# Routing tables of a mixture-of-experts stage spread over the shared expert's blocks, with a third row buffer

**Profile.** How to read it: one execution, slowest core, us unless ns; L and a number is a source line. 1 busy time by engine, 2 the same in 40 slices (tenths; PEclk the granted TensorE clock), 3 DMA queues, 4 the chain that set the end, 5 groups by cost and what they waited for, 6 DMA issues and landing times.

```text
span 770.2 us, 13963 instructions
## 1 busy us (share of the span) xinstructions
PE 668.7 (87%) x4136; PEld 327.3 (43%) x4136; DVE 400.5 (52%) x1439; ACT 357.2 (46%) x672; POOL 434.8 (56%) x640
## 2 busy tenths in 40 slices
PE   3378989999999999988899895889999999999992
PEld 1235545555555555554445343433333333333330
DVE  3488788888888888762224367333222222222220
ACT  3237666666666666555323110124444444444441
POOL 2567688788777777656310000115775767757752
PEclk9579899999999999998999997999999999999997
DMA  9723334433333343211396920434555655564520
GB/s 335 204 77 93 100 99 114 114 106 101 98 104 107 107 113 114 80 31 37 109 420 233 418 88 27 139 108 83 111 125 108 142 133 114 111 135 78 88 40 1
DMA packets 64473, 95.18 MB, mean 124 GB/s; under 512 B 18064, under 2 KB 42768, under 8 KB 62224
## 3 DMA queue, kind: packets, MB, share of 16 engines
q1 hardware_dynamic: 50048, 66.75, 27.8%
q0 software_dynamic: 9600, 18.89, 13.5%
q10 hardware_dynamic: 4752, 8.65, 3.3%
HBM read 50.99 MB, written 19.14 MB: 91 GB/s over the span
## 4 chain that ended last, share of the span: by engine, by line
PE 72%; DVE 13%; issue 5%; DMA 5%; POOL 2%; SPq 1%; ACT 1%; ACTq 0%; DVEq 0%; POOLq 0%
PE bank L757 18%; PE bank L788 9%; PE bank L585 6%; PE bank L555 5%; PE bank L571 4%; DVE bank L1140 4%; PE bank L635 4%; PE bank L737 3%; PE bank L744 3%; PE bank L776 3%; PE bank L721 2%; PE bank L612 2%; PE bank L768 2%; DMA rows<-xn_rows 2%; PE bank L597 2%
## 5 line engine op out<-in xcount | busy, mean ns | idle before, releaser
L1140 DVE CUSTOM_DVE_ANT_0 bank<-bank,cb 128x192 f32<-128x192 f32 (+1 forms) x512 | 186.9, 415 | 53.2 <-PE bank L555 51.7
L927 ACT ACTIVATE wgu<-bank 128x384 f32<-128x384 f32 (+1 forms) x256 | 125.3, 544 | 57.6 <-PE bank L571 57.0
L757 PE MATMUL bank<-wgu,rowsT 128*64 x320 | 145.9, 598 | 2.8 <-DVE X L1394 2.3
L759 PE MATMUL bank<-X,rowsT 128*64 128x512 f32 x320 | 145.9, 598 | 0.0
L1379 DVE TENSOR_TENSOR act_in<-act_in,bank 128x256 f32<-128x256 f32 x56 | 23.6, 421 | 216.0 <-ACT act_in L1029 215.9
L555 PE MATMUL bank<-wgu 96*128 96x192 bf16 (+1 forms) x512 | 95.6, 272 | 21.3 <-DMA wgu<-wgu 11.7
L441 POOL TENSOR_SCALAR_AFFINE_SELECT wgu<-wgu 128x512 f32<-128x512 f32 (+1 forms) x128 | 74.5, 582 | 66.6 <-ACT wgu L927 66.2
L492 POOL DMA_INDIRECT rows<-xn_rows,gather_i x40 | 42.9, 1074 | 112.1 <-PE bank L737 93.4
L508 POOL DMA_INDIRECT out<-y_out,scatter_i x40 | 62.3, 1558 | 38.2 <-issue 22.0
L571 PE MATMUL bank<-wgu 99*128 99x192 bf16 (+1 forms) x512 | 73.8, 266 | 11.5 <-DMA wgu<-wgu 6.7
L508 POOL DMA_INDIRECT out<-y_out,scatter x40 | 61.9, 1548 | 37.0 <-DMA out<-y_out,scatter_i 17.3
(11 more groups left out here) (173 smaller groups left out, 1053.8 us busy)
## 6 DMA issues: line engine op xcount, KB each, us to landing
wgu<-wgu SPq DMA_DIRECT2D x192, 128.0 KB, 2.5
wgu<-w_gu SPq DMA_DIRECT2D x16, 1024.0 KB, 11.6
X<-w_d SPq DMA_DIRECT2D x16, 512.0 KB, 3.9
out<-y_out ACTq DMA_DIRECT2D x17, 256.0 KB, 3.6
wgu<-ctx SPq DMA_DIRECT2D x16, 256.0 KB, 3.1
xn_rows<-xn SPq DMA_DIRECT2D x16, 256.0 KB, 2.4
rows<-xn_rows ACTq DMA_DIRECT2D x16, 256.0 KB, 2.8
X<-x SPq DMA_DIRECT2D x1, 3072.0 KB, 15.3
```

What stands on the lines that cost most here:

```text
L757: mm(gb[k.buf][0:GROUP, :], rowsT[:, k.buf, c, 0:GROUP], wgu[:, bass.ds(e * 2048 + 512 * c, 512)], start=(c == 0), stop=(c == 3))
L759: last = mm(gb[k.buf][GROUP:P, :], rowsT[:, k.buf, c, GROUP:P], gu_half[:, k.buf, 512 * c:512 * c + 512], start=(c == 0), stop=(c == 3))
L927: nc.scalar.activation(probs[j % 4][:, 2 * half:2 * half + 2, 0:w], s2[half][:].rearrange("p (j c) -> p j c", j=2)[:, :, 0:w], ACT.Exp, sc ...
L1140: last = v.tensor_tensor_reduce(o, o, cb[:, B_MASK + off:B_MASK + off + w], 1.0, MASKED * 2.0, ALU.add, ALU.max, rowmaxes[n % 2][:, h + i, ...
```

**Starting point.**

| what | value |
|---|---|
| median of 3 runs | 771.68 us (771.51 to 775.23) |
| the profiled execution | 771.9 us, span 770.2 us |
| PE busy | 668.7 us (87%) |
| DVE busy | 400.5 us (52%) |
| ACT busy | 357.2 us (46%) |
| POOL busy | 434.8 us (56%) |

**Task.**

```python
x = x + xattn(layernorm(x), ctx)     # 16 sequences, 128 channels x 512, 8 heads, band of 64
# then, with xt = layernorm(x), 2048 rows of 512:
logits = xt @ Wr.T + bias            # 16 experts
probs = softmax(logits)
topk_val, topk_idx = top_k(probs, 2)
w = topk_val / (sum(topk_val) + 1e-9)
g = einsum("th,ehi->tei", xt, Wg); u = einsum("th,ehi->tei", xt, Wu)   # inner size 256
y = einsum("tei,eih->teh", silu(g) * u, Wd)
routed = einsum("tke,tk,teh->th", one_hot(topk_idx), w, y)
shared = silu(xt @ sWg) * (xt @ sWu) @ sWd
x = x + routed + shared
```

**Modification.** VectorE's routing is cut into named pieces, each set between the activation product and the result of a shared block or behind them. The ranks and the counts are written to different columns of one bank in one step of TensorE, which takes away two round trips; the two matmuls by zeros that opened and closed the table are gone. Each chunk of the table follows one shared block. Rows have three buffers for shared and routed blocks alike, and a load is issued a block earlier. The expert table's scratch moves to other columns of X. The last shared down stands ahead of the first routed gate/up.

```diff
-        before = scratch[:, 0:SLOTS * EXPERTS]...
+        before = X[:, 4:7, :].rearrange("p a t -> p (a t)")[:, 0:SLOTS * EXPERTS]...
@@ tensor
-            def ranks():
+            def ranks_and_counts():
                 pe.wait_ge(member_ready, 1)
...
+                for t in range(SEQS):
+                    last = mm(rb[:, AT_COUNT:AT_TABLE], ones, member[:, t, :], start=(t == 0), stop=(t == SEQS - 1))
                 last.then_inc(rank_mm, 1)
-            def counts():
-                pe.wait_ge(ranks_read, 1)
...
-                pe.wait_ge(counts_read, 1)
-                mm(rb[:, 0:TABLE], ones, cb[:, B_ZERO:B_ZERO + TABLE], start=True,
-                   stop=False).then_inc(table_mm, 1)
...
-            for k in range(DRAINED, 9):
-                pe_step(Turn(k, 0, 2))
-            ranks()
-            pe_step(Turn(9, 0, 2))
-            counts()
-            for k in range(10, 12):
-                pe_step(Turn(k, 0, 2))
-            chunk(0)
-            chunk(1)
-            pe_step(Turn(12, 0, 2))
-            chunk(2)
-            chunk(3)
-            tables()
-            for k in range(13, 16):
-                pe_step(Turn(k, 0, 2))
-            turn_act(Turn(15, 0, 2))
-            turn_rows(Turn(17, 0, 2), False)
+            pe_step(Turn(DRAINED, 0, 2))
+            pe_step(Turn(DRAINED + 1, 0, 2))
+            ranks_and_counts()
+            pe_step(Turn(DRAINED + 2, 0, 2))
+            pe_step(Turn(DRAINED + 3, 0, 2))
+            chunk(0)
+            pe_step(Turn(DRAINED + 4, 0, 2))
+            chunk(1)
+            pe_step(Turn(DRAINED + 5, 0, 2))
+            chunk(2)
+            pe_step(Turn(DRAINED + 6, 0, 2))
+            chunk(3)
+            for k in range(DRAINED + 7, SEQS):
+                pe_step(Turn(k, 0, 2))
+            turn_act(Turn(SEQS - 1, 0, 2))
+            turn_rows(Turn(SEQS + 1, 0, 2), False)
+            down(Turn(SEQS - 1, 0, 2))
@@ scalar
             def load_rows(k):
-                after(act, t_mm, k.n - 1)
-                act.dma_start(rows[:, k.buf, :], ...).then_inc(rows_in[k.buf], 16)
+                after(act, t_mm, k.n - 2)
+                act.dma_start(rows[:, k.n % 3, :], ...).then_inc(rows_in[k.n % 3], 16)
...
                 if load:
-                    load_rows(k.plus(2))
+                    load_rows(k.plus(3))
@@ vector
-            routing_choice()
-            result(Turn(DRAINED - 1, 0, 2))
-            for k in range(DRAINED + 1, 9):
-                step_experts(Turn(k, 0, 2))
-            copy_ranks()
-            step_experts(Turn(9, 0, 2))
-            copy_counts()
-            routing_gates()
-            routing_slots()
-            step_experts(Turn(10, 0, 2))
-            routing_blocks()
-            routing_chunk(0)
-            step_experts(Turn(11, 0, 2))
-            routing_chunk(1)
-            routing_chunk(2)
-            step_experts(Turn(12, 0, 2))
-            routing_chunk(3)
-            routing_tables()
...
+            softmax()
+            choice(0)
+            activate(Turn(DRAINED, 0, 2))
+            without_first()
+            result(Turn(DRAINED - 1, 0, 2))
+            choice(1)
+            members()
+            activate(Turn(DRAINED + 1, 0, 2))
+            routing_gates()
+            result(Turn(DRAINED, 0, 2))
+            copy_ranks_and_counts()
+            expert_starts()
+            activate(Turn(DRAINED + 2, 0, 2))
+            result(Turn(DRAINED + 1, 0, 2))
+            slots()
+            routing_chunk(0)
+            activate(Turn(DRAINED + 3, 0, 2))
+            result(Turn(DRAINED + 2, 0, 2))
+            routing_chunk(1)
+            activate(Turn(DRAINED + 4, 0, 2))
+            result(Turn(DRAINED + 3, 0, 2))
+            routing_chunk(2)
+            group_experts()
+            activate(Turn(DRAINED + 5, 0, 2))
+            result(Turn(DRAINED + 4, 0, 2))
+            routing_chunk(3)
+            activate(Turn(DRAINED + 6, 0, 2))
+            result(Turn(DRAINED + 5, 0, 2))
+            places_and_orders()
+            routing_tables()
+            activate(Turn(DRAINED + 7, 0, 2))
+            result(Turn(DRAINED + 6, 0, 2))
...
             result(Turn(SEQS - 1, 0, 2))
             dve.wait_ge(y_ready, SEQS)
             copy_half(Turn(SEQS + 1, 0, 2))
+            activate(Turn(SEQS, 0, 2))
             copy_half(Turn(SEQS + 2, 0, 2))
```

More of the change, by code:

```diff
@@ L62 @@
 TABLE = 5 * BLOCKS
+AT_COUNT = SEQS * EXPERTS
+AT_TABLE = AT_COUNT + EXPERTS
 class Turn:
@@ L215, in xattn_moe_kernel @@
         hot_col = scratch[:, 512:512 + 4 * TABLE].bitcast(BF16).rearrange("p (q g b) -> p q g b", q=8, g=5)
-        before = scratch[:, 0:SLOTS * EXPERTS].rearrange("p (b e) -> p b e", b=SLOTS)
+        before = X[:, 4:7, :].rearrange("p a t -> p (a t)")[:, 0:SLOTS * EXPERTS].rearrange("p (b e) -> p b e", b=SLOTS)
         table = scratch[:, 1500:1500 + TABLE]
@@ L231, in xattn_moe_kernel @@
         experts_in = sem("experts_in")
-        rows_in = [sem(f"rows_in{i}") for i in range(2)]
+        rows_in = [sem(f"rows_in{i}") for i in range(3)]
         wd_in, wd_copied = sem("wd_in"), sem("wd_copied")
@@ L265, in xattn_moe_kernel @@
         route, shifted, exp_done = sem("route"), sem("shifted"), sem("exp_done")
-        ranks_read, counts_read = sem("ranks_read"), sem("counts_read")
         half_ready = sem("half_ready")
@@ L487, in gather @@
             def gather(j):
[L488 to L491, removed]
+                held = (SEQS + j) % 3
+                pool.wait_ge(t_mm, SEQS + j - 2)
                 nc.gpsimd.indirect_dma_start(
-                    rows[:, j % 3, :], None, xn_rows[:, :],
+                    rows[:, held, :], None, xn_rows[:, :],
                     bass.IndirectOffsetOnAxis(ap=gather_i[:, j:j + 1], axis=0),
-                    bounds_check=TOKENS - 1, oob_is_err=True).then_inc(gathered[j % 3], 16)
+                    bounds_check=TOKENS - 1, oob_is_err=True).then_inc(gathered[held], 16)
             def add_group(j, g):
@@ L728, in turn_rows @@
             def turn_rows(k, shared):
+                held = k.n % 3
                 if shared:
-                    held = k.buf
-                    pe.wait_ge(rows_in[held], 16 * (k.round + 1))
+                    pe.wait_ge(rows_in[held], 16 * (k.n // 3 + 1))
                 else:
-                    held = (k.n - SEQS) % 3
                     pe.wait_ge(gathered[held], 16 * ((k.n - SEQS) // 3 + 1))
@@ L797, in ranks @@
                 m = member[:].rearrange("p n e -> p (n e)")
-                mm(rb[:, 0:256], tri, m, start=True, stop=False)
+                mm(rb[:, 0:AT_COUNT], tri, m, start=True, stop=False)
                 for t in range(SEQS - 1):
                     later = SEQS - 1 - t
-                    last = mm(rb[:, 16 * (t + 1):256].rearrange("p (n e) -> p n e", e=EXPERTS), ones,
-                              member[:, t:t + 1, :].to_broadcast([P, later, EXPERTS]),
-                              start=False, stop=(later == 1))
+                    mm(rb[:, 16 * (t + 1):256].rearrange("p (n e) -> p n e", e=EXPERTS), ones,
+                       member[:, t:t + 1, :].to_broadcast([P, later, EXPERTS]), start=False, stop=(later == 1))
+                for t in range(SEQS):
+                    last = mm(rb[:, AT_COUNT:AT_TABLE], ones, member[:, t, :], start=(t == 0), stop=(t == SEQS - 1))
                 last.then_inc(rank_mm, 1)
-            def counts():
-                ones = cb[:, B_ONES:B_ONES + P]
-                pe.wait_ge(ranks_read, 1)
-                for t in range(SEQS):
-                    last = mm(rb[:, 0:EXPERTS], ones, member[:, t, :], start=(t == 0), stop=(t == SEQS - 1))
-                last.then_inc(rank_mm, 1)
-                pe.wait_ge(counts_read, 1)
-                mm(rb[:, 0:TABLE], ones, cb[:, B_ZERO:B_ZERO + TABLE], start=True,
-                   stop=False).then_inc(table_mm, 1)
             def chunk(trip):
@@ L820, in chunk @@
                 for q in range(8):
-                    last = mm(rb[:, 0:TABLE], hot_row[:, q, :], hot_col[:, q, :, :].rearrange("p g b -> p (g b)"),
-                              start=False, stop=False)
+                    last = mm(rb[:, AT_TABLE:AT_TABLE + TABLE], hot_row[:, q, :], hot_col[:, q, :, :].rearrange("p g b -> p (g b)"),
+                              start=(trip == 0 and q == 0), stop=(trip == 3 and q == 7))
                 last.then_inc(table_mm, 1)
-            def tables():
-                mm(rb[:, 0:TABLE], cb[:, B_ONES:B_ONES + P], cb[:, B_ZERO:B_ZERO + TABLE], start=False,
-                   stop=True).then_inc(table_mm, 1)
             for U in range(FIRST_UNIT, LAST_UNIT + 1):
@@ L839, in routed_step @@
                 routed_gate_up(k, expert)
-                if k.n == SEQS:
-                    down(k.plus(-1))
-                else:
+                if k.n > SEQS:
                     routed_down(k.plus(-1), place)
@@ L970, in step @@
                 if U == DRAIN - 4:
-                    for k in range(2):
```

(88 more changed lines are left out.)

**Outcome.** Faster: a run takes 3.0% less time than it did.

The changed kernel takes 751.73 us (median of 4 runs, 745.17 to 752.36) against 773.45 us (771.51 to 775.85) for the kernel before: ratio 0.9696, 95% interval 0.9661 to 0.9732. The 773.45 us are from four runs; three of them gave the 771.68 us above. The profiled execution took 751.67 us, with a span of 749.6 us against 770.2 us.

The account below looks back on a forecast made before the run. TensorE sets the pace, held up by VectorE's routing chain. Idle 13.3 + 3.6 us, clock 5.5, counts 0.5, less 1.1 for the remaining wait, plus roughly 1 at routed blocks: about 22.9 us gained, 749 us predicted, range 744 to 757.

Parts of the forecast that it names:

- Waits for VectorE's products: Chunk matmuls: TensorE's three waits for VectorE's one-hot products, 13.3 us, fall to one of about 1 us before the first chunk.
- Waits for rows: Shared blocks: TensorE's two waits for a loaded block of rows, 3.6 us, both covered by the third row buffer.
- Lower clock behind the gaps: TensorE matmuls after waits: about 5.5 us of slower clock regained, 1.7 at the last gate/up, 0.7 each at two chunks.
- The round trip for counts: Routing counts: their round trip goes, a gain of 0.5 us.
- The first routed blocks: TensorE's 2.3 us wait for a weight copy becomes about 1.5 us for the activation; roughly 1 us gained.
- The way to 784 us: Shared blocks: VectorE's order delays products, TensorE waits 3.5 us in nearly all ten; 35 us lost against 23; slower 0.02.
- The routed stage simply starts earlier: Routed stage behind the changed part: TensorE-bound, it was to start earlier; no separate gain given.

**Why the prediction was right.**

The prediction was 749 us; 751.73 us were measured, inside 744 to 757. The forecast gain was 22.9 us (its terms add up to 22.8). The medians differ by 21.7 us, and in the traces the touched stretch, from the first gate/up of shared block 6 to the first gate/up of routed block 1, became 23.5 us shorter. The main cause is that TensorE no longer waits for VectorE's routing steps: its waits for the chunks' products fell from 13.3 us to 1.1 us, over half of the 23.5 us. The expert table is out of the way of the first chunk, and a whole shared block (5.8 us) runs while VectorE makes the next chunk's products (3.5 us).

- **Waits for VectorE's products, 13.3 us, down to about 1.1.** Measured 13.3 and 1.14 us. The two causes were separated. In the kernel before with only the expert table moved behind the last chunk the stretch fell by 6.8 us: the 6.1 us wait went and did not return. In the changed kernel with only the chunks paired again it grew by 8.8 us: two waits of 3.58 us came back.
- **Waits for rows, 3.6 us, both covered by the third buffer.** Both are gone, but this step had the reason for the second wrong: the buffer was not needed for it. With two buffers put back in the changed kernel only one wait of the matmuls returned (2.0 us), and the stretch grew by 3.9 us. The second load landed just in time because the ranks and counts now stand ahead of block 8's gate/up. Nor was the buffer enough by itself: alone in the kernel before it removed both waits, but TensorE then waited 1.5 us for a copy of ScalarE, which was held up by VectorE's late result of block 5. In the changed kernel that result stands ahead of the second top-one choice, and the wait is not there.
- **Lower clock behind the gaps, 5.5 us.** The matmuls that ran at the lower level before took about 5.5 us more than the same groups take at the upper one: 1.1 us in a down, 0.6, 0.8 and 1.7 us in three gate/ups and 0.7 us in each of two chunks. That it came out so closely is in part luck, as this is also the least certain term: two traces with the same three chunk waits (6.12, 3.58 and 3.58 us) differed by 1.8 us in the matmuls behind them. The Trainium skill, page "TensorE: Matmul & The Clock Gate", Part 1, names two states of the clock gate and says that activity releases it from the lower one. The traces agree in the levels: stretches at 0.50 and 1.00 of full speed, and a return to 1.00 once the matmuls went on.
- **The round trip for counts, 0.5 us.** The 0.48 us wait is gone in the trace; it was not tested alone.
- **The first routed blocks, about 1 us.** From block 15's gate/up to routed block 1's it went from 15.7 to 15.0 us, a gain of 0.7. The forecast had one wait of 1.5 us for the activation; the trace shows 0.99 us there and 0.97 us at the last down, which stands right behind its own turn and waits for ScalarE's copy.
- **The way to 784 us, in which each shared product is delayed behind a table step and TensorE waits 3.5 us in nearly every block.** It did not come: VectorE was 80% to 93% busy between 440 and 470 us, and TensorE waited once, for 1.14 us.
- **The routed stage simply starts earlier.** It does: 255.4 and 255.5 us remain behind the stretch.

Two small terms were not in the sum. TensorE's idle time in the stretch fell by 17.1 us (20.2 to 3.1); with the 5.5 us of clock that makes 22.6 of the 23.5. The two matmuls by zeros are 0.2 us. The other 0.7 us or so are ends of matmuls: the last two gate/up matmuls of a block take 1.02 us where TensorE waits behind them and 0.86 us up to the start of the next group where it does not, and there are five waits fewer.

The 2.7 us between 749 and 751.7 do not come from the touched stage. The profiled run of the changed kernel reached the stretch 2.8 us later than the one before, a lag already there at the first router matmul, at 121.5 instead of 118.7 us. The kernel with only the chunks paired again is the same as the changed one up to there and had no such lag (119.5 us, and block 6 at 417.5), and the four runs of the changed kernel lie between 745.2 and 752.4 us. That fits scatter between runs; what makes the start differ was not tried.

The parts run alone do not add up to the whole. The expert table (6.8), pairing (8.8) and row buffer (3.9) make 19.5 of 23.5 us. The rest holds the second row wait (1.5), the count round trip (0.5) and the end of the stage (0.7). The remaining 1.3 us are, by my estimate from the matmuls' times, 0.5 us of lower clock, the 0.2 us of matmuls by zeros, and ends of matmuls. All of this rest is read in the traces and was not tested. Each part is one trace against one trace, so the uncertainty of the clock goes into it; by the medians the three parts gave 9.3, 6.2 and 2.3 us, 17.8 of 21.7.

**What to carry to other kernels.**

Where two engines pass a chain of small steps back and forth beside bulk work, set one chain step between two bulk blocks and not two together: the bulk block that stands between is what hides the other engine's step (8.8 us here for two pairs). Move off the chain whatever its next consumer does not read; the 7 us expert table ahead of the first chunk cost 6.8 us and nothing behind the last. Before paying for a buffer, look at what the wait hides: with the rows on time in the old order, a store that waited for a late result cost 1.5 us in their place.

**What the runs showed of the hardware.**

- A gap need not be long to bring the lower clock. In the changed kernel with two row buffers, behind a wait of 2.01 us with TensorE at 1.00 before it, the next two slices of 2 us showed 0.64 and 0.51, and 1.7 us were lost, nearly as much as the wait itself.
- Equal gaps do not cost the same. In the trace with the chunks paired again a wait of 3.58 us was followed by a chunk of 0.86 us and a gate/up of 2.76 us, and another, 17 us later, by 1.51 and 4.79 us. In the kernel before, a wait of 2.33 us ahead of routed block 1 was followed by no lower clock (1.00 from 514 to 520 us). The Trainium skill, page "TensorE: Matmul & The Clock Gate", Part 1, says that the number of slow matmuls at a kernel's start varies from run to run. No run here tests that start; what the traces show is the middle of a kernel, where the matmuls behind the same three waits differed by 1.8 us between two kernels that differ in one VectorE step.
- A load of 256 KB on ScalarE's queue, beside loads of 1 MB of expert weights at 416 GB/s in all, took 7.3 and 8.5 us to land in the kernel before, and up to 10.2 us with the third buffer alone, against 2.5 us at best.
